# Cross units two turns behind their self units, side work spread over the slots, five row buffers for the expert blocks

## What was changed

The step list with 16 slots and 16 further steps becomes a list of 16 slots. Cross units run for group t-2 (`d`) and self units for group t (`c`); `x` (t-1) is the group whose cross projections are made, `a` (t+1) the group in layer one, and `e` (t-3) the group whose rows get places and are scattered. All that stood in the further steps, and layer one, has a fixed slot, between two units. There are two more, partly filled, turns. The mixed weights are made in slots 14, 15, 0 and 1. The key tiles are written once by ScalarE (`kev`) and spread under the head mask by GpSimd (`mask_keys`), where ScalarE wrote four masked copies; the query scaling goes from VectorE to ScalarE; GpSimd also copies the context once more and the normalised rows into `RW`. In the blocks, `rw` has five buffers and `we` four, each with a wait of its own, and the hidden tiles lie in the space of `km`. The rest of the diff moves the operations, unchanged, to their new slots and renumbers the semaphores.

```diff
+def unit(k, G):
+
+    if 0 <= k < UNITS and G.d is not None:
+        return 1, G.d, k
+    if UNITS <= k < SLOTS and G.c is not None:
+        return 0, G.c, k - UNITS
+    if -UNITS <= k < 0 and G.x is not None:
+        return 0, G.x, k + UNITS
     return None
...
-        def turns(eng, iteration):
-
-            iteration(-1, 0, None, None, 1)
-            iteration(0, 1, 0, None, 2)
-            iteration(1, 2, 1, 0, 3, 0, CUT)
-            with eng.Fori(2, NG - 2) as t:
-                iteration(t - 1, t, t - 1, t - 2, t + 1, CUT, STEPS)
-                iteration(t, t + 1, t, t - 1, t + 2, 0, CUT)
-            iteration(NG - 3, NG - 2, NG - 3, NG - 4, NG - 1, CUT, STEPS)
-            iteration(NG - 2, NG - 1, NG - 2, NG - 3, None)
-            iteration(NG - 1, None, NG - 1, NG - 2, None)
-            iteration(NG, None, None, NG - 1, None)
...
+        def cycles(eng, cycle):
+
+            for t in range(-1, 3):
+                cycle(groups(t))
+            with eng.Fori(3, NG - 1) as t:
+                cycle(Groups(t, t + 1, t - 1, t, t - 2, t - 3))
+            for t in range(NG - 1, NG + 3):
+                cycle(groups(t))
...
+        rw = [sb(f"rw{i}", [P, 2, WIDE]) for i in range(ROWS)]
+        we = [[sb(f"we{i}{k}", [P, HID + FC * P + FC]) for k in range(2)] for i in range(SETS)]
...
-        hid = [[sb(f"hid{i}{k}", [P, FC, 2 * P]) for k in range(2)] for i in range(2)]
+        hid = [[km[0][:, 2 * i + k].rearrange("p (f u) t -> p f (u t)", f=FC) for k in range(2)] for i in range(2)]
...
                                   for k, most in enumerate((DUMMY, E1 - 1, E1 - 1)))
-                if i >= 3:
-                    sp.wait_ge(by_p, 2 * (i - 2))
-                    sp.wait_ge(by_s, i - 2)
-                sp.dma_start(rw[i % 3][:], block_at(row)).then_inc(row_in[i % 3], 16)
+                if i >= ROWS:
+                    sp.wait_ge(by_s, i - ROWS + 1)
+                sp.dma_start(rw[i % ROWS][:], block_at(row)).then_inc(row_in[i % ROWS], 16)
+                if i >= SETS:
+                    sp.wait_ge(by_p, 2 * (i - SETS + 1))
                 for k, e in enumerate((high, low)):
-                    sp.dma_start(we[i % 3][k][:], d["experts"][bass.ds(e, 1), :, :]
-                                 .rearrange("o p c -> p (o c)")).then_inc(we_in[i % 3], 16)
+                    sp.dma_start(we[i % SETS][k][:], d["experts"][bass.ds(e, 1), :, :]
+                                 .rearrange("o p c -> p (o c)")).then_inc(we_in[i % SETS], 16)
 
...
+            def mask_keys(w, nk, done, ready, g, name, many):
+
+                for b in range(GROUP):
+                    gp.wait_ge(ready, at(g, name, b + 1 if many else 1))
+                    nc.gpsimd.tensor_tensor(
+                        km[w][:, b, :, 0:nk],
+                        kev[w][:, b, 0:nk].rearrange("p (o t) -> p o t", o=1).broadcast_to([P, 4, nk]),
+                        rmask[:].rearrange("p (r o) -> p r o", o=1).broadcast_to([P, 4, nk]),
+                        ALU.mult).then_inc(done, 1)
...
+                    if c is not None and k == 7:
+                        mask_keys(0, TOK, k_s, ke_s, c, "ke_s", True)
...
+                    if x is not None and k == 12:
+                        mask_keys(1, KEYS, kc_s, kce_s, x, "kce_s", False)
...
-                    b = j - 10
-                    act.wait_ge(bc_s, at(a, "bc_s", 3))
-                    act.wait_ge(k_p, at(a, "k_p", 1))
-                    for r in range(4):
-                        nc.scalar.activation(km[0][:, b, r, :], psT[:, 1, b * P:(b + 1) * P], ACT.Identity,
-                                             bias=kb_b[:, b, r:r + 1], scale=rmask[:, r:r + 1]).then_inc(k_s, 1)
...
+                    act.wait_ge(k_p, at(c, "k_p", 1))
+                    for b in range(GROUP):
+                        nc.scalar.activation(kev[0][:, b, :], psA[:, b * P:(b + 1) * P], ACT.Identity,
+                                             bias=bc[:, b, 1:2]).then_inc(ke_s, 1)
...
+                if e is not None and k == 0:
+                    top2_weights(e, 1)
+                if a is not None and k == 0:
+                    statistics(a, 0)
+                if c is not None and k in (0, 1):
+                    mixed_weights(c, 2 + k)
+                if a is not None and k == 1:
+                    normalise(a, 0)
...
+                if x is not None and k == 10:
+                    mask_values(x)
+                if a is not None and k == 11:
+                    top2_ranks(a, 0)
+                if a is not None and k == 13:
+                    top2_weights(a, 0)
+                if a is not None and k in (14, 15):
+                    mixed_weights(a, k - 14)
+                if d_ is not None and k == 15:
+                    top2_ranks(d_, 1)
+
...
-                if j == 2 and d_ is not None:
-                    top2_weights(d_, 1)
-                if a is not None and 1 <= j < E0 + 1:
-                    mixed_weights(a, j - 1)
...
+            def cycle(G):
+                for k in range(SLOTS):
+                    now = unit(k, G)
+                    if now is not None:
+                        scores(*now)
+                    end = ending(k, 0, G)
...
+                    now = unit(k - 2, G)
                     if now is not None:
-                        transpose_probs(t, c, d_, *now)
-                    now = unit(k - 3, groups)
+                        transpose_probs(*now)
+                    first_task(G, k)
+                    now = unit(k - 3, G)
                     if now is not None:
-                        values(t, c, d_, *now)
-                    if d_ is not None and j == 8:
-                        positions(d_)
-                    end = ending(k, 1, groups)
+                        values(*now)
+                    end = ending(k, 1, G)
                     if end is not None:
-                        output(t, *end)
-                    branch(t, a, c, d_, k)
-                    front(t, a, c, d_, j)
-                if end_ == STEPS and c is not None:
-
-                    scores(t + 1, None, c, 1, 0)
```

More of the change, by code:

```diff
@@ L32 @@
+from collections import namedtuple
 from contextlib import ExitStack
@@ L62, with ending @@
 SLOTS = 2 * UNITS
+ROWS = 5
+SETS = 4
+Groups = namedtuple("Groups", "t a x c d e")
 BANKS = 3
[L64 to L74, removed]
-    return None
[L78 to L93, removed]
+def unit(k, G):
[5 more added lines that the diff above has]
+        return 0, G.x, k + UNITS
+    return None
+def ending(k, later, G):
+    for b in range(GROUP):
+        first = 2 * b + 5 + later
+        if G.d is not None and k == first:
+            return 1, G.d, b
+        if G.c is not None and k == UNITS + first:
+            return 0, G.c, b
+        if G.x is not None and k == UNITS + first - SLOTS:
+            return 0, G.x, b
     return None
@@ L125, in at, with num, tail, nn @@
         return g * per[name] + n
+    def num(w, g, n):
+        if w == 0:
+            return n if isinstance(g, int) and g == 0 else 2 * UNITS * (g - 1) + UNITS + n
+        gap = UNITS if isinstance(g, int) and g == NG - 1 else 0
+        return 2 * UNITS * (g + 1) + n - gap
+    def tail(w, g, b):
+        if w == 0:
+            return b if isinstance(g, int) and g == 0 else UNITS * (g - 1) + GROUP + b
+        gap = GROUP if isinstance(g, int) and g == NG - 1 else 0
+        return UNITS * (g + 1) + b - gap
+    def nn(v):
+        return max(v, 0) if isinstance(v, int) else v
     with ctx:
@@ L456, in _ @@
             sp.dma_start(msk_in[:], rows("mask", 0)).then_inc(m_in, 16)
-            next_inputs(0)
-            next_inputs(1)
+            for g in range(3):
+                next_inputs(g)
             next_mask(0)
-            with sp.Fori(1, NG - 2) as t:
+            next_inputs(3)
+            next_mask(1)
+            with sp.Fori(3, NG - 2) as t:
                 next_inputs(t + 1)
-                next_mask(t)
+                next_mask(t - 1)
+            next_mask(NG - 3)
             next_mask(NG - 2)
@@ L590, in scatter, with copies @@
                         RW[:, b, :], None, bounds_check=DUMMY - 1, oob_is_err=False).then_inc(sc_d, 16)
[L592 to L604, removed]
+            def copies(x, c, a):
+                if x is not None:
+                    gp.wait_ge(kc_p, at(x, "kc_p", 1))
+                    gp.wait_ge(vc_p, at(x, "vc_p", 1))
+                if c is not None:
+                    nc.gpsimd.tensor_tensor(CTk[1][:, :, 0:KEYS], CTk[0][:, :, 0:KEYS],
+                                            onet[:].rearrange("p (o c) -> p o c", o=1)
+                                            .broadcast_to([P, GROUP, KEYS]), ALU.mult).then_inc(ctk2_s, 1)
+                if a is not None:
+                    gp.wait_ge(cts, at(a, "cts", 1))
+                    if c is not None:
+                        gp.wait_ge(ctk2_s, at(c, "ctk2_s", 1))
```

(192 more changed lines are left out.)

694 lines of the change are left out of this document (336 added, 358 removed).

## The computation

```
x = x + xattn(ctx, ctx, layernorm(x))                    # L0: one head, 120 keys
h = layernorm(x)                                         # L0 ffn: gate on the mean of h over tokens,
w = top2_softmax(relu(mean(h) @ Wg1 + bg1) @ Wg2 + bg2)  # 2 of 4 expert projections per sequence
q, k, v = (h @ sum_e w[e] W[e] + w @ b for Wq, Wk, Wv)   # W mixed per sequence
x = x + softmax(q k / sqrt(8)) v @ Wo + bo               # 16 heads of width 8, 128 keys
x = x + masked_attention(layernorm(x), ctx) @ Wo + bo    # L1: 16 heads of width 8, 120 keys, int mask
y = layernorm(x)                                         # L1 ffn: router, top 2 of 8 experts per token
x = x + sum_e combine[t, e] * (gelu(y w1[e] + b1[e]) w2[e] + b2[e])   # hidden width 256
```

## The kernel as it stood

| what | value |
|---|---|
| time, median of 3 | 2465.96 us (2465.86 to 2466.46) |
| the profiled execution | 2466.06 us, span 2464.3 us |
| granted TensorE clock, mean | 0.796 |
| TensorE (PE) busy | 1724.0 us, 70% |
| VectorE (DVE) busy | 1359.5 us, 55% |
| ScalarE (ACT) busy | 1144.2 us, 46% |
| GpSimd (POOL) busy | 541.9 us, 22% |
| one turn of the pipeline, 696.3 to 805.5 us | 109.2 us |

### Its profile

How to read it: one execution, slowest core, us unless ns; L and a number is a source line. 1 busy time by engine, 2 the same in 40 slices (tenths; PEclk the granted TensorE clock), 3 DMA queues, 4 the chain that set the end, 5 groups by cost and what they waited for, 6 DMA issues and landing times. The chain is left out here.

```text
span 2464.3 us, 38506 instructions
## 1 busy us (share of the span) xinstructions
PE 1724.0 (70%) x11832; PEld 1157.8 (47%) x11832; DVE 1359.5 (55%) x3869; ACT 1144.2 (46%) x2895; POOL 541.9 (22%) x831
## 2 busy tenths in 40 slices
PE   3777769686786869687776968779835555555555
PEld 2444445354444545354544535445424555555555
DVE  3578677686867767686867768687621111111111
ACT  1565647474565647465564746557512222222221
POOL 2012130313213130321313031221211111111112
PEclk9788879697888869697887969788757777777777
DMA  1000000000000000000000000000033222222221
GB/s 54 9 9 10 18 18 5 17 5 17 9 14 19 7 17 5 17 5 17 9 17 17 5 17 5 13 9 10 9 117 110 86 87 86 87 88 86 86 78 65
DMA packets 65415, 83.59 MB, mean 34 GB/s; under 512 B 18282, under 2 KB 34982, under 8 KB 65280
## 3 DMA queue, kind: packets, MB, share of 16 engines
q1 hardware_dynamic: 58368, 69.41, 8.8%
q0 software_dynamic: 6912, 12.75, 1.5%
HBM read 61.67 MB, written 24.10 MB: 35 GB/s over the span
## 5 line engine op out<-in xcount | busy, mean ns | idle before, releaser
L1014 DVE TENSOR_REDUCE nm<-psS 128x4 f32<-128x480 f32 (+1 forms) x512 | 340.9, 666 | 188.8 <-PE psS L1181 187.7
L707 ACT ACTIVATE pt<-psT 128x1024 f32<-128x1024 f32 (+1 forms) x256 | 263.3, 1028 | 208.4 <-PE psT L1349 207.8
L1181 PE MATMUL psS<-km,qg 32*128 32x480 f32 (+1 forms) x1024 | 317.5, 699 | 27.2 <-DVE sd L1026 27.2
L723 ACT ACTIVATE pr<-psS,nm 128x120 f32<-128x120 f32 (+1 forms) x1024 | 289.1, 376 | 6.9 <-DVE nm L1018 6.6
L1349 PE MATMUL psT<-ident,pr 128*120 128x128 f32 (+1 forms) x2048 | 288.6, 287 | 0.0
L1349 PEld LDWEIGHTS psT<-ident,pr 128*120 128x120 f32 (+1 forms) x2048 | 244.5, 146 | 50.1 <-ACT pr L723 29.7
L529 POOL TENSOR_TENSOR ve<-mv,epst 128x1 f32<-128x1 f32 x128 | 29.7, 232 | 1017.3 <-DVE mv L877 1017.3
L641 POOL DMA_INDIRECT out_x<-res,where x120 | 116.5, 971 | 522.3 <-DVE res L1173 446.0
L716 ACT ACTIVATE pr<-sd 128x512 f32<-128x512 f32 (+1 forms) x256 | 158.3, 618 | 155.4 <-DVE sd L1026 155.4
L1181 PE MATMUL psS<-xt,we 128*128 128x256 f32 x480 | 196.6, 583 | 0.4 <-ACT hid L818 0.4
L1181 PE MATMUL psS<-mbig,identb 128*128 128x480 bf16 x256 | 90.0, 414 | 150.0 <-DVE sd L1026 147.4
(11 more groups left out here) (213 smaller groups left out, 3000.8 us busy)
## 6 DMA issues: line engine op xcount, KB each, us to landing
we<-in_experts SPq DMA_DIRECT2D x120, 257.0 KB, 3.1
rw<-sorted_rows SPq DMA_DIRECT2D x60, 260.0 KB, 2.6
sorted_rows<-empty SPq DMA_DIRECT2D x29, 260.0 KB, 2.3
X<-in_x SPq DMA_DIRECT2D x16, 256.0 KB, 2.7
ctx_in<-in_ctx SPq DMA_DIRECT2D x16, 240.0 KB, 2.8
msk_in<-in_mask SPq DMA_DIRECT2D x16, 240.0 KB, 2.6
out_x<-res,where POOLq DMA_INDIRECT x120, 3.3
sorted_rows<-RW,dest POOLq DMA_INDIRECT x64, 2.5
```

Source lines behind the costliest of these rows:

```text
L707: nc.scalar.activation(pt[i % 2][0:nk], psT[0:nk].rearrange("p a (h t) -> p (a h) t", t=P), ACT.Copy).then_inc(pt_s, 1)
L723: last = nc.scalar.activation(pr[i % 2][:, 4 + r, 0:nk], score_bank(w, n, 1)[:, r * nk:(r + 1) * nk], ACT.Exp, bias=nm[w][:, n // 2, h:h + 1])
L1014: nc.vector.tensor_reduce(m, src, AX_X, ALU.max, negate=True).then_inc(nm_s, 1)
L1181: return nc.tensor.matmul(out, lhsT, rhs, start=start, stop=stop, **kw)
```

## Expected

New turns were bounded by the sums of VectorE's and TensorE's work, blocks by TensorE once the row wait went. Turns 1260 + blocks 282 + rest 309 + added part turns 50 = 1901 us; predicted 1900, 8 in 10 between 1790 and 2010.

## Measured

Change in run time: -22.3%.

The kernel after the change takes 1917.17 us (median of 4, 1916.71 to 1917.93) against 2466.21 us before. The ratio is 0.7773, with a 95% interval of 0.7759 to 0.7786. The profiled execution has a span of 1914.9 us and a mean granted clock of 0.872, where 2464.3 us and 0.796 stood.

The account below looks back on a forecast made before the run.

Parts of the forecast that it names:

- The wait for the rows leaves the chain: In the blocks: five buffers start the load about two blocks earlier, removing 4.1 us of waiting from each 10.44 us block.
- The clock rises when the pause goes: In the blocks: without TensorE's pause for the rows, the clock should rise from 0.72 to the slots' 0.93.
- A block of 4.7 us: Each of 60 blocks: 6.0 us of TensorE work, times 0.72 / 0.93, is 4.7 us; 282 us in all.
- The target of 0.93: In the blocks: the slots' TensorE clock, which the blocks were expected to reach from 0.72.
- A turn of 90 us: Full turns: 90 us instead of 109.2, above sums of VectorE 79.8 and TensorE 77.5 us; 14 x 90 = 1260 us.
- the 2 us of query scaling: In a turn: some 2 us of query scaling come off VectorE's summed work of 79.8 us.
- hold slots 14, 15, 0 and 1 for 8 to 9 us each: In a turn: mixed weights, 3.3 us per expert, make VectorE hold these slots about 8 to 9 us, against a mean near 4.9.
- its way to a slower kernel: Turns: psA round trips stop engines every slot, TensorE's clock stays low; turn 116 us, blocks gain nothing, about 2610 us; slower 0.04.
- Two added part turns at 50 us: Outside the full turns: the two added, partly filled turns cost some 50 us.
- the rest: Outside full turns and blocks: start, part turns and the table of blocks, 309 us, carried unchanged into the sum.

## Afterwards

### Why the prediction was right, and where its terms were off

The main cause of the 549 us is the deeper buffers of the blocks, above all the five for the rows. With the blocks put back to three row buffers and three weight sets, and all else of the change in place, the kernel took 2286.8 us: 369.6 us more than the changed kernel's 1917.2. The remaining 180 us lie in the turns: up to the first fill the traces differ by 180.9 us. Of the many moves within the turns, only the key masks were tried by themselves.

**The wait for the rows leaves the chain: right.** The prediction read 4.1 us of waiting in every block of 10.44 us and held that five buffers start the load early enough. The wait is gone from the trace. It takes both kinds of buffers: five for the rows with three weight sets gave 1980.4 us, since the rows' load then stands in the one queue behind a weights' load that waits for its set. Four sets with three row buffers gave 2289.4 us, no gain. The prediction named the row buffers alone.

**The clock rises when the pause goes: right, and too small.** In the blocks the granted clock rose from 0.73 to 0.98, 1.00 in steady state. That the pause had held it down was shown by keeping the wait and filling it: with four unused matmuls ahead of each wait the clock was 1.00, and the kernel took 2169.6 us instead of 2286.8. The Trainium skill, in "TensorE: Matmul & The Clock Gate", section "HAM oscillation — how this bites in real kernels", describes a matmul loop that waits for a DMA in every step and therefore begins each step at half clock. This trace agrees: the first layer took 3.62 us in each block after the pause and takes 1.89 us without it.

**A block of 4.7 us: the term mis-sized.** The step was TensorE's busy time of 6.0 us, scaled by the mean clocks, 0.72 to 0.93. It measured 238.6 / 60 = 4.0 us over the stage and 3.79 us in steady state. The mean clock of the blocks was taken over the pause too, so it overstated the clock at which the work ran. Four stretches of one block of the kernel before show it, the first layer with the transposes ahead of it, the second layer, and two parts of the pause (busy of PE, PEld, DVE, ACT, POOL, then the clock):

```profile
2209.93:2213.80 3.87, 3.87 (x10) 3.18 (x11) 0.00 (x0) 1.22 (x3) 0.26 (x1) 0.50 0.32 104
2213.80:2216.20 2.40, 2.40 (x17) 2.22 (x15) 0.00 (x0) 0.84 (x2) 0.00 (x0) 0.79 0.00 0
2216.20:2218.00 1.80, 0.04 (x1) 0.00 (x0) 1.29 (x5) 0.00 (x0) 0.00 (x0) 1.00 0.00 0
2218.00:2220.30 2.30, 0.00 (x0) 0.00 (x0) 0.00 (x0) 0.00 (x0) 1.67 (x2) 0.54 0.60 197
```

The first layer ran at 0.50, and its 3.62 us against 1.89 us at clock 1.00 is nearly the full factor of two. The target of 0.93, the clock in the slots of the kernel before, was too low as well. The blocks came out 238.6 us where the prediction had 282.

**A turn of 90 us: the term mis-sized, to the other side.** It measured 95.6 us, which is 78 us over the 14 turns that the prediction counted. Two parts of that step failed. First, VectorE's work in a turn did not fall by the 2 us of query scaling; it rose from 79.8 to 80.3 us. The query scaling did leave (1.9 us) and the mixed weights took 2.7 us less, but other operations took longer, the floors of the cross units (128x4) alone by 2.5 us. A part of this comes from the key masks that went to GpSimd, which hold up VectorE's operations beside them. With three quarters of these multiplications left out, VectorE's busy time was 76.9 us, the turn 92.2 us and the kernel 1873.6 us. The Trainium skill, in "SBUF — State Buffer", section "SBUF: two separate sides", states that VectorE and GpSimd share one pair of ports, which one instruction holds to its end while the other is blocked; among others this holds for a VectorE instruction with two inputs in SBUF beside a GpSimd instruction that reads SBUF. The trace fits it: `eq<-lg`, which is of this kind, with 64 elements took 1.02 us beside GpSimd's masks, and the four times larger one elsewhere in the turn 0.42 us.

Second, the prediction had VectorE hold slots 14, 15, 0 and 1 for 8 to 9 us each and TensorE set the others at its own pace. The four slots took 4.8, 7.7, 8.9 and 7.1 us, for the most part less than said. The prediction had 3.3 us of mixed weights for each of four experts, but those of the first are a plain scaling of 1.4 us, before as after, and those of the others ran faster (0.61 us each instead of 0.83). But the twelve others took 67 us together, 5.6 us each. The longest was slot 6, at 9.6 us (slot 11 took 8.0, of which the masks held 2.3), and its timeline in the changed kernel shows a stop of TensorE:

```profile
909.48 0.66 DVE L1086 TENSOR_TENSOR sd<-psS,nm 128x480 f32<-128x480 f32 x1
...
912.44 1.12 DVE L1034 SCALAR_TENSOR_TENSOR X<-psA,rda,XB 128x128 f32<-128x128 f32 x4
...
913.71 1.13 PE L1223 MATMUL psA<-XT,wc 128*128 128x128 f32 x8 [2.20 <-DVE X L1034]
...
915.43 1.97 PE L1223 MATMUL psS<-km,qg 32*128 32x480 f32 x4
...
918.77 1.91 PE L1466 MATMUL psT<-ident,pr 128*120 128x128 f32 x8
...
919.10 0.66 DVE L1086 TENSOR_TENSOR sd<-psS,nm 128x480 f32<-128x480 f32 x1
```

The key projection (`psA<-XT,wc`) needs the one psA bank, which VectorE empties late in its slot. TensorE stops for 2.2 us, and the next scores and transposes take 1.97 and 1.91 us, where the last ones before the stop took 1.07 and 1.04: the granted clock is 1.00 up to the end of the stop and 0.50 from 916.0 to 919.1 us. The prediction had such stops through psA only in its way to a slower kernel, in every slot; one of this length came in one slot of sixteen, and the next longest was 1.1 us. That they cost what the slot shows is read from the trace, not tried; what else makes the twelve slots longer than expected stays open.

**Two added part turns at 50 us: too dear, by the prediction's count of turns.** The changed kernel has only 12 full turns (297.4 to 1444.6 us, read at VectorE's `sd` in slot 0, 95.6 us each) and eight partly filled ones, where the kernel before has 14 and four. Counted as 14 turns all the same, what is left up to the fills is 1638.1 - 14 x 95.6 = 300 us after and 1819.0 - 14 x 109.2 = 290 us before. By that count the additional turns cost about 10 us.

That the sum of 1901 us stands so close to the span of 1914.9 us is luck, as its errors offset each other: +78 us in the turns, -40 in the part turns, -43 in the blocks (238.6 for 282), and +18 in the rest, which the prediction had too small since it took 60 x 10.44 = 626 us for the blocks before, where the trace has 607.7 from the first block at 1856.6 us on.

### What to carry to other kernels

When a loop over blocks stalls on a load, count what the stall costs twice: the wait itself, and TensorE's lower clock in the work behind it (here 117 of 370 us). Read the clock from the durations of the work right after the stall, not from the stage's mean clock. When loads share one queue, a deeper buffer for one of them helps only as far as the waits of the loads ahead of it in the queue allow.

When work is moved to an engine with time to spare, look at what stands beside it in time: with 4.9 of 7.9 us of masks a turn taken off GpSimd, VectorE's busy time fell by 3.5 us, and VectorE was the fuller engine of the two.

### What the runs showed of the hardware that was not expected

- Unused matmuls in a wait made the kernel faster, 2286.8 to 2169.6 us, as long as they fitted into the wait; twice as many (6.9 us a block in place of 3.4) took it to 2312.9 us, still at clock 1.00.
- A pause of about 1 us in each block left the clock at 1.00 (five row buffers, three sets); one of about 4 us left it at 0.73.
- VectorE's operations changed their length with their place in the list. The mixed weights fell from 0.83 to 0.61 us each when they moved to other slots, and the floors of the cross units (128x4) rose from 0.23 to 0.39 us. The longest floors (1.32 us at 878.73 us, 0.94 us at 918.12 us) stand beside GpSimd's operations in the trace, but only the masks were tried: with three quarters of them left out the floors took 0.33 us and the mixed weights stayed at 0.61 us.

```profile
L1164 DVE SCALAR_TENSOR_TENSOR wc<-ff_w,wgt,wc 128x384 f32<-128x384 f32 x12 | 6.6, 611 | 0.0
...
L1078 DVE TENSOR_SCALAR nm<-nm,floor 128x4 f32<-128x4 f32 x16 | 6.2, 390 | 0.6
```

These are groups by form in one turn of the changed kernel (busy us, mean ns); the first answers to the kernel before's 829 ns a piece.
